# A fused token mixer, scan and mixture of experts: w3 as the stationary operand for pairs of experts

## Chip, cores and metric

One core of one Trainium2 chip. The time is the device time of one execution of the program, in microseconds (us); the median of three runs stands for a kernel.

## What is computed

For each of 16 items, from an image `x[b]` (64 channels, 128 x 128) and 128 text tokens:

1. *Tokens.* A 32 x 32 grid of queries is sampled from the image. Each query and each of 8 points has a learned offset; the image is sampled bilinearly there, projected to keys and values, and the query attends over its 8 points. This gives 1024 tokens of 64 channels, and the text tokens are appended: 1152 tokens.
2. *Scan.* A complex linear recurrence over the 16 items (the items are its time axis), added to the tokens.
3. *Mixture of experts (FFN).* After a layer norm, a gate of 16 logits picks two experts per token, and

```
dispatch = the two gate weights of a token, zero for its other 14 experts
hidden   = silu(x @ w1[e]) * (x @ w2[e])        (64 -> 128, all 16 experts)
out      = h + sum over e of dispatch[:, e] * (hidden @ w3[e])   (128 -> 64)
```

All experts are computed for all tokens. The result is 16 x 1152 x 64 floats.

## The kernel before

Each engine runs a list of pieces in an order written out by hand-planned strings (`ORDER`: one letter is one piece of an item, and neighbouring items overlap). Semaphores tie the engines together.

*Token part of an item.* PE transposes the image (A1, L715, four 128 x 128 transposes to a piece) and interpolates the queries (A2, L728, which puts 32 weight columns at each of four column positions of the array). Table rows go to DRAM. POOL gathers the points by indirect DMA (G, L574: 32 pieces of two gathers), and after each piece clears a small tile `rest` `RESTS` = 2 times (L581). DVE weights the corners (D1, `wsam`, L1053), PE sums them by transposes (D2, L693, eight to a piece) and projects them (D3, L703, two 256-column matmuls to a piece), ACT copies, and DVE does scores and softmax. There are 16 pieces each of D1, D2 and D3 to an item.

*FFN part of an item.* The 1152 tokens are three groups of 384. For a group, one PSUM bank, `bank_p`, serves the transposes P2 and P6, the scan matmuls P3 (L657 with 128 contraction rows, L658 with 64), P4 (L663) and the gate logits P7 (L681). DVE makes the dispatch weights of a group in P8 (`disp`, tokens on partitions, 16 experts on the free axis, L1035 to L1043). A slot is one expert of one group; there are 768 in all:

- X: PE makes h1 and h2 with four fp32r matmuls of 384 columns into three rotating banks `bank_h` (L628, L629); ACT takes the silu of h1 (L787); DVE multiplies it with h2 into `hid` (L964), hidden units on partitions and 384 tokens on the free axis.
- W: PE multiplies three blocks of 128 tokens of `hid`, as the stationary operand, with the 64 columns of `w3[e]` into one of two `bank_o` (L637), tokens on partitions. A float32 matmul stands in the trace as two records, so this is six records.
- Z: DVE adds each block, times the token's dispatch weight, to `ob` (three operations, L975; the first expert starts from `h2`).

After the last expert SP stores `ob`.

Of the kernel before, what the change touches and what calls it, by code (L numbers as in the profile page):

```python
# [56 lines left out]
RESTS = 2  # L57
HB = 4
OFFSET_SCALE = 4.0
# [18 lines left out]
def grid():  # L78
# [44 lines left out]
    ("M2", "sp"): [(i,) for i in range(3)],  # L123
# [26 lines left out]
    ("W", "pe"): [(i, j) for i in range(3) for j in range(16)],  # L150
# [3 lines left out]
    ("Z", "dve"): [(i, j) for i in range(3) for j in range(16)],  # L154
# [3 lines left out]
        "aaaaaaaaaaaaaaaabbbbbbbbcdehiaaaaaaaallmmalaaalmmlalamamabbblbbbbblcmdmelhilmamaalalasmatmualaaawaly",  # L158
        "GmaGmGFGFlGFGFGFGFGlFGmFGmFGFlGFGaFFGaalambGmFbbsltFuFbblbmbbmwclyGdGFGelGFmsGmtFGlFGFuGFGFGlFGmFwmG",
        "FlGFyGFFhGilmGmFlGFGFGFlGFmsGmtFGFulGFGFGFaalGFmGFmwGlFGFyGFGFGFlaGmFGmFGFlGFGFFaGaalmaGmFalGsFtGFuG",  # L160
        "FlGFmGFmwGFalyGFGFaGFaGFlGamFGmFGFlsGFtaGFaGFlaumGFmaGFblbGFbbbGFblwbmbGmFGlFyGFcGFGFdlGFmGFmeGFlGFs",
        "GtFGFGulFhGmiFGmFGlFaaGalFwmGFmGFyGFlGaFGaFaaaGFGFGFGFlsGFtmGFmGFulGFGlFaGFmGFmwGFlGFylGFGmFaGmFaGFl",
        "GFaGlFamGFsmGtFaGlFaGFuFGalGFmbbmGFbbGbFbwbGFblGFylGFcGmFGmFdGFlGFelGFmGFsmGtFGlFGFluhGiFmGFmGFaaGFw",
        "GaFaGFyFGaGFaGaaFGFGFlGFGFlsGFtmGFmGFulGFGlFaGFmGFmwGFlGFylGFGmFaGmFaGFlGFaGFlaGmFsmGtFaGlFaGFuFaGbl",
        "GFmbmGFbbGbFbwbGFblGFylGFcGmFGmFdGFlGFelGFmGFsmGtFGlFGFuhGliFmGFmGFaaGFwGaFaGFyFGaGFaGaaFGFGFlGFGFls",
        "GFtmGFmGFulGFGlFaGFmGFmwGFlGFylGFGmFaGmFaGFlGFaGFalGFmsGmtFaGlFaGFuFaGbblGFmGFmbbGbFbwbGFblGFylGFcGm",
        "FGmFdGFlGFelGFmGFsmGtFGlFGFuhGiFlGFmGFmaaGFwGaFaGFyFGaGFaGaaFGFGFlGFGFlsGFtmGFmGFulGFGlFaGFmGFmwGFlG",
# [12 lines left out]
        "GFlGFylGFGmFaGmFaGFlGFaGFalGFmsGmtFaGlFaGFuFaGblGFmbmGFbbGbFbwbGFblGFylGFcGmFGmFdGFlGFelGFmGFsmGtFGl",  # L180
        "FGFuhGilFGmFGmFaaGFwGaFaGFyFGaGFaGaaFGFGFlGFGFlsGFtmGFmGFulGFGlFaGFmGFmwGFlGFylGFGmFaGmFaGFlGFaGFalG",
        "FmsGmtFaGlFaGFuFaGblGFmbGmFbbGbFbwbGFblGFylGFcGmFGmFdGFlGFelGFmGFsmGtFGlFGFuhGiFlGFmGFmGFwGFGFyFGGFG",
        "FGFGFlGFGFlsGFtmGFmGFulGFGlFmGFGFmwGFlGFyGlFGmFGmFGFlGFGFGFlsGmtmFGFGlFuGFFGGlFmmGFwGFlGFyGFlGFmGFmG",
        "FGlFGFGFsGFtlGFmGFmuGlFGFGFGFwGlFGmFymGFGFGFGFGFGFGFsGFtGFGFuGFGFGFGFwGFGFyGFGFGFGFGFGFGFsGFtGFGFuGF",
        "GFGFGFwGFGFyGFGFGFGFGFGFGFGFGFGFGFGFGFGFGFGFGFGFGFFF",
    ),
    "act": (
        "aaaaaaaaaaaaaaaabcdghaaaaaaaalmmaaaalmmalamamablcmdmgBhlmmaaaalasmatmaaaawalGmyaGmGGGGGGGlGmGmGGBGaG",
        "aalamGmstlmbmwcGydGGlGmsGmtGGgGGGlGmwmGGBGyhGlmGmGGGlGmsGmtGGGGaalGmGmwGGGyGGlaGmGmGGBGaGaalmaGmaGst",
        "GGlGmGmwGaGyGaGaGlGamGmGsGtaGaGlamGmaGBGGlwmbGmGGycGGdlGmGmGGsGtGgGlhGmGmGaaGalwmGmGGByGaGaaaaGGGGls",  # L190
        "GtmGmGGGlaGmGmwGGlGyGmaGmaGGaGlamGsmGtaGBaGGalGmmGGwGbGlGycGmGmdGGlGmGsmGtgGGlhGmGmGaaGwGaBGaGaGyaGa",
        "aGGGGlsGtmGmGGGlaGmGmwGGlGyGmaGmaGGaGlaGmsmGtaGBaGaGlGmmGGwGbGlGycGmGmdGGlGmGsmGtGgGhGlmGmGaaGwGaBGa",
        "GaGyaGaaGGGGlsGtmGmGGGlaGmGmwGGlGyGmaGmaGGaGalGmsGmtaGBaGaGlGmGmGwGbGlGycGmGmdGGlGmGsmGtGgGhGlGmGmaa",
        "GwGaBGaGaGyaGaaGGGGlsGtmGmGGGlaGmGmwGGlGyGmaGmaGGaGaGlsmGtmaGBaGaGlGmGmGwGbGlGycGmGmdGGlGmGsmGtGgGhG",
        "lGmGmaaGwGaBGaGaGyaGaaGGGGlsGtmGmGGGlaGmGmwGGlGyGmaGmaGGaGalGmsGmtaGBaGaGlGmmGGwGbGlGycGmGmdGGlGmGsm",
        "GtGgGhGlGmGmaaGwGaBGaGaayGaGaGGGGlsGtmGmGGGlaGmGmwGGlGyGmaGmaGGaGaGlsmGtmaGBaGaGlGmGmGwGbGlGycGmGmdG",
        "GlGmGsmGtGgGhGlmGmGaaGwGaBGaGaayGGaaGGGGlsGtmGmGGGlaGmGmwGGlGyGmaGmaGGaGalGmsGmtaGBaGaGlGmGmGwGbGlGy",
        "cGmGmdGGlGmGsmGtGgGhGlGmGmaaGwGaBGaGaGyaGaaGGGGlsGtmGmGGGlaGmGmwGGlGyGmaGmaGGaGlaGmsmGtaGBaGaGlGmmGG",
        "wGbGlGycGmGmdGGlGmGsmGtGgGGlhGmGmaaGwGBGaGaaGyaGaaGGGGlsGtmGmGGGlaGmGmwGGlGyGmaGmaGGaGaGlsGmtmaGBaGa",
        "GlGmGmGwGbGlGycGmGmdGGlGmGsmGtgGGhGlGmGmaaGwGaBGaGaayGGaaGGGGlsGtmGmGGGlaGmGmwGGlGyGmaGmaGGaGalGmsGm",  # L200
        "taGBaGaGlGmGmGwGbGlGycGmGmdGGlGmGsmGtGgGhGlGmGmaaGwGaBGaGaayGaGaGGGGlsGtmGmGGGlaGmGmwGGlGyGmaGmaGGaG",
        "alGmsGmtaGBaGaGlGmmGGwGbGlGycGmGmdGGlGmGsmGtGgGhGlGmGmaaGwGaBGaGaGyaGaaGGGGlsGtmGmGGGlaGmGmwGGlGyGma",
        "GmaGGaGalGmsGmtaGBaGaGlGmGmGwGbGlGycGmGmdGGlGmGsmGtGgGhGlGmGmGwGBGGGyGGGGGlsGtmGmGGGlmGGmwGGGlyGmGmG",
        "GGGlsGmtmGGBGGGlmmGwGGGlyGmGmGGGGsGtlGmGmGGGGwGlGmmGyGGBGGGGsGtGGGGGGwGGGyGGGGGGsGtGGGGGGwGGGyGGGGGG",
        "GGGGGGGGGGGG",
    ),
# [996 lines left out]
```

## Time and profile before

| | |
|---|---|
| median of 3 runs | 2320.62 us (2315.28 to 2321.72) |
| profiled execution, its own time | 2306.16 us |
| its span on the core | 2304.3 us |
| mean granted TensorE clock | 0.949 |
| PE, DVE, POOL, ACT busy | 88%, 87%, 73%, 41% of the span |

The profile is of one execution. "Busy" is the time in which an engine had at least one instruction under way; a matmul's end is modelled, so that in a run of matmuls the next one starts before the last one's end is drawn. How often PE can start one is therefore read from the starts, not from the durations. Times in the timeline count from the start of the span.

### The profile page before, as it was taken

What the parts mean: (1) busy time and instruction counts of PE and PEld (TensorE: products, weight loads), DVE (VectorE), ACT (ScalarE), POOL (GpSimd) and SP (SyncE); (2) the same over time, 40 slices, a digit from 0 to 9 for tenths busy, and PEclk for the clock granted to TensorE, in tenths of its full rate; (3) what the DMA queues carried; (4) which work ended last, traced back from release to release, by engine and by line L of the source; (5) the groups of instructions that cost most, each with busy time, mean ns of one, the idle gap of its engine ahead of it and who ended that gap; (6) DMA issues with size and microseconds to landing.
All of it is one profiled execution on the core that took longest, in us unless ns stands there. A gap on an engine that the chain in (4) does not pass through costs nothing.

```text
span 2304.3 us, 46464 instructions
## 1 busy us (share of the span) xinstructions
PE 2034.4 (88%) x15249; PEld 1842.3 (80%) x15249; DVE 1995.7 (87%) x6209; ACT 941.8 (41%) x2040; POOL 1690.9 (73%) x2169
## 2 busy tenths in 40 slices
PE   2468889989899998989999998999999899998889
PEld 1357678888888888888888888888888788888788
DVE  1247899899989999998999999998999999899988
ACT  1224334444444344444434444443444444343333
POOL 0478787888787887878788787878778787878810
PEclk9768999999999999999999999999999999998989
DMA  8766626566553665656455666636466663632200
GB/s 204 219 198 174 180 78 186 158 181 182 141 167 111 174 174 167 183 162 173 112 169 153 169 182 168 177 91 192 135 171 182 169 178 110 178 110 71 69 16 6
DMA packets 363149, 346.84 MB, mean 151 GB/s; under 512 B 49312, under 2 KB 313632, under 8 KB 362784
## 3 DMA queue, kind: packets, MB, share of 16 engines
q1 hardware_dynamic: 313760, 209.59, 33.5%
q0 software_dynamic: 49152, 134.28, 19.7%
q8 instruction: 124, 2.03, 0.4%
q14 instruction: 113, 0.93, 0.1%
HBM read 205.89 MB, written 137.89 MB: 149 GB/s over the span
## 4 chain that ended last, share of the span: by engine, by line
PE 40%; DVE 27%; POOL 17%; issue 11%; DMA 4%; ACT 1%; DVEq 0%; SPq 0%; POOLq 0%
POOL gath L574 11%; PE bank_o L637 10%; PE bank_h L628 6%; PE bank_d L693 6%; PE bank_h L629 6%; PE bank_d L703 5%; DVE ob L975 5%; POOL rest L581 4%; DVE wsam L1053 4%; DMA gath<-table,idx 4%; DVE hid L964 3%; DVE v_sb L1088 2%; DVE v_sb L1081 2%; PE bank_a L715 1%; DVE k_sb L1059 1%
## 5 line engine op out<-in xcount | busy, mean ns | idle before, releaser
L574 POOL DMA_INDIRECT gath<-table,idx x1024 | 1137.7, 1111 | 268.4 <-issue 238.9
L637 PEld LDWEIGHTS bank_o<-w_sb,hid 128*128 128x128 f32 x4608 | 629.8, 197 | 68.7 <-issue 60.7
L637 PE MATMUL bank_o<-w_sb,hid 128*128 128x64 f32 x4608 | 626.4, 274 | 30.4 <-DVE ob L975 29.9
L628 PE MATMUL bank_h<-xsplit,w 128*128 128x384 f32 x1536 | 611.8, 398 | 37.7 <-DVE hid L964 35.5
L787 ACT ACTIVATE silu<-bank_h 128x384 f32<-128x384 f32 x768 | 380.3, 495 | 439.2 <-PE bank_h L629 431.5
L629 PE MATMUL bank_h<-xsplit,w 128*128 128x384 f32 x1536 | 530.3, 345 | 0.0
L975 DVE SCALAR_TENSOR_TENSOR ob<-bank_o,disp,ob 128x64 f32<-128x64 f32 x2160 | 475.4, 275 | 4.8 <-PE bank_o L637 4.4
L581 POOL MEMSET rest<- 1x400 f32 x1024 | 432.3, 422 | 29.6
L964 DVE TENSOR_TENSOR hid<-silu,bank_h 128x384 f32<-128x384 f32 x768 | 420.0, 547 | 25.7 <-ACT silu L787 20.5
L693 PE MATMUL bank_d<-eye,wsam 128*128 128x128 f32 x2048 | 295.1, 291 | 83.8 <-DVE wsam L1053 82.4
L1053 DVE TENSOR_TENSOR wsam<-gath,cw 128x1024 f32<-128x1024 f32 x256 | 311.8, 1218 | 60.6 <-DMA gath<-table,idx 52.1
L628 PEld LDWEIGHTS bank_h<-xsplit,w 128*128 128x128 f32 x1536 | 301.4, 196 | 60.1 <-DVE hid L964 31.1
L693 PEld LDWEIGHTS bank_d<-eye,wsam 128*128 128x128 f32 x2048 | 247.0, 152 | 105.1 <-DVE wsam L1053 101.5
L629 PEld LDWEIGHTS bank_h<-xsplit,w 128*128 128x128 f32 x1536 | 302.1, 197 | 2.8
L703 PE MATMUL bank_d<-w_kv,samT 128*128 128x256 f32 x1024 | 283.2, 400 | 9.3 <-ACT v_sb L824 5.2
L715 PE MATMUL bank_a<-eye,xin 128*128 128x128 f32 x1024 | 174.1, 297 | 86.0 <-DMA xin<-x_dram 39.8
L594 POOL TENSOR_TENSOR lns<-lns,neghalf 128x3 f32<-128x3 f32 x96 | 94.2, 982 | 191.7 <-DVE lns L943 191.4
L839 ACT COPY pixmaj<-bank_a 128x512 f32<-128x512 f32 x256 | 150.2, 587 | 201.2 <-PE bank_a L715 201.0
L715 PEld LDWEIGHTS bank_a<-eye,xin 128*128 128x128 f32 x1024 | 130.6, 159 | 109.5 <-issue 57.9
L703 PEld LDWEIGHTS bank_d<-w_kv,samT 128*128 128x128 f32 x1024 | 184.9, 196 | 41.4 <-issue 18.3
L820 ACT COPY k_sb<-bank_d 128x256 f32<-128x256 f32 x256 | 95.4, 373 | 243.2 <-PE bank_d L703 243.2
L1059 DVE TENSOR_TENSOR k_sb<-k_sb,q_sb 128x256 f32<-128x256 f32 x256 | 107.0, 418 | 89.2 <-ACT v_sb L824 89.1
(142 smaller groups left out, 1865.5 us busy)
## 6 DMA issues: line engine op xcount, KB each, us to landing
table<-pixmaj SPq DMA_DIRECT2D x80, 1024.0 KB, 12.1
xin<-x_dram SPq DMA_DIRECT2D x256, 256.0 KB
table<-pixmaj SPq DMA_DIRECT2D x32, 960.0 KB, 8.5
table<-pixmaj SPq DMA_DIRECT2D x16, 1088.0 KB
gath<-table,idx POOLq DMA_INDIRECT x1024
out_dram<-ob SPq DMA_DIRECT2D x48, 96.0 KB
gath<-w_dram SPq DMA_DIRECT2D x4, 512.0 KB, 8.7
interp_sb<-interp_dram SPq DMA_DIRECT2D x1, 1024.0 KB, 5.6
```

The lines of the kernel that those rows point to most:

```text
L574: pool.indirect_dma_start(out=gath[buf][:, p, :, :].rearrange("p a c -> p (a c)"), out_offset=None, in_=table[par], in_offset=bass.Indirec ...
L581: nc.gpsimd.memset(rest[:], 0.0).then_inc(rested, 1)
L628: mm(bank[:, 0:GC], w12[:, e, which, 0, :], xsplit[gp][:], start=True, stop=False)
L629: mm(bank[:, 0:GC], w12[:, e, which, 1, :], xsplit[gp][:], start=False, stop=True).then_inc(ready, 1)
L637: last = mm(bank_o[n % 2][:, C * k:C * (k + 1)], hid[:, n % HB, 128 * k:128 * (k + 1)], w3_sb[:, e, :], start=True, stop=True)
L693: last = mm(bank_d[:, 128 * (2 * f + pair):128 * (2 * f + pair + 1)], wsam[:, corner, 2 * pair:2 * pair + 2, :].rearrange("p n c -> p (n c)"),
L703: last = mm(bank_d[:, 256 * i:256 * (i + 1)], samT[:, 2 * f + i, :], w_kv[:], start=True, stop=True)
L715: last = mm(bank_a[:, 128 * r:128 * (r + 1)], xin[u % 2][:, HW * (4 * (c % 2) + r):HW * (4 * (c % 2) + r + 1)], eye[:], start=True, stop=T ...
L787: nc.scalar.activation(silu[e % 2][:], bank_h[r][:, 0:GC], ACT.Silu).then_inc(silu_done, 1)
L964: tt(hid[:, n % HB, :], silu[e % 2][:], bank_h[r][:, 0:GC], ALU.mult).then_inc(hid_done, 1)
L975: stt(ob[gp][:, k, :], bank_o[n % 2][:, C * k:C * (k + 1)], disp[gp][:, k, e:e + 1], (ob[gp] if e else h2[g])[:, k, :], ALU.mult, ALU.add) ...
L1053: tt(wsam[:].rearrange("p a n c -> p n a c"), gath[j % GB][:, 4 * f:4 * f + 4, :, :], spread(w, 3, C), ALU.mult).then_inc(weighted, 1)
```

## The change

For a pair of experts, w3 becomes the stationary operand: two float32 matmuls of 384 columns with 64 weight columns each, the even expert into partitions 0 to 63 of `bank_o` and the odd one into 64 to 127. There is one `bank_o` now and a new bank `bank_z`. The pair's output has channels on partitions and tokens on the free axis. It is multiplied there with the dispatch weights, spread over the 64 channels of each half (`wide`), into one of five `scaled` tiles. After four pairs, PE sums these over the pairs by twelve accumulating transposes into `bank_z` (Z), tokens on partitions again, and DVE adds the two column halves to `ob` (M2).

To make `wide`, DVE writes `disp` as a rounded fp32r part and its remainder (`dispr`), PE turns it (P9), ACT copies it (`dispT`, 64 partitions), and for each pair PE multiplies it with a 0/1 matrix `sel` (R, 64 contraction rows, 128 weight columns, fp32r, into `bank_p`) and ACT copies the result to `wide`. P2 of the next group waits for the eighth of these copies, since it writes `bank_p`.

`RESTS` goes from 2 to 1: one clearing of `rest` for each pair of gathers. The orders of all five engines are new. On PE, neighbouring pieces (or the two halves of P3) that use another shape of the array (128 x 128; 64 rows: L658 and R; 64 columns: W; 32 columns: A2) meet 280 times in the order before and 1553 times in the new one. Of the added 1273 meetings, 384 go into a W, and 106 of the W stand right before an R, 52 right behind one.

```diff
-RESTS = 2
+RESTS = 1
 HB = 4
+PAIRS = NE // 2
+HALF = PAIRS // 2
+SB = 5
...
-    ("W", "pe"): [(i, j) for i in range(3) for j in range(16)],
-    ("Z", "dve"): [(i, j) for i in range(3) for j in range(16)],
+    ("M2", "dve"): [(i, j) for i in range(3) for j in range(2)],
+    ("P9", "pe"): [(i,) for i in range(3)],
+    ("P9", "act"): [(i,) for i in range(3)],
+    ("R", "pe"): [(i, j) for i in range(3) for j in range(8)],
+    ("R", "act"): [(i, j) for i in range(3) for j in range(8)],
+    ("W", "pe"): [(i, j) for i in range(3) for j in range(8)],
+    ("W", "dve"): [(i, j) for i in range(3) for j in range(8)],
+    ("Z", "pe"): [(i, j) for i in range(3) for j in range(2)],
...
                     elif kind == "W":
-                        pe.wait_ge(hid_done, n + 1)
-                        wait(pe, eo_added, GT * (n - 1))
+                        pe.wait_ge(hid_done, 2 * n + 2)
+                        wait(pe, eo_scaled, n)
+                        for h in range(2):
+                            last = mm(bank_o[C * h:C * (h + 1), 0:GC], w3_sb[:, 2 * q + h, :], hid[:, (2 * n + h) % HB, :],
+                                      start=True, stop=True)
+                        last.then_inc(eo_ready, 1)
+                    elif kind == "Z":
+                        pe.wait_ge(eo_scaled, n + HALF)
+                        wait(pe, mix_v, 4 * (NGRP * b + g) + 2 * half)
                         for k in range(GT):
-                            last = mm(bank_o[n % 2][:, C * k:C * (k + 1)], hid[:, n % HB, 128 * k:128 * (k + 1)],
-                                      w3_sb[:, e, :], start=True, stop=True)
-                        last.then_inc(eo_ready, 1)
+                            for q in range(HALF):
+                                last = mm(bank_z[:, 128 * k:128 * (k + 1)], scaled[(n + q) % SB][:, 128 * k:128 * (k + 1)],
+                                          eye[:], start=q == 0, stop=q == HALF - 1, is_transpose=True)
+                        last.then_inc(mix_ready, 1)
...
+                    elif kind == "R":
+                        pe.wait_ge(dispT_stored, NGRP * b + g + 1)
+                        if q:
+                            pe.wait_ge(wide_stored, n)
+                        mm(bank_p[:, 0:GC], sel[:, 128 * q:128 * (q + 1)], dispT[:], start=True, stop=True).then_inc(wide_ready, 1)
...
-                        wait(pe, top_s, TOP_N * (NGRP * b + g - 1) + 1)
+                        wait(pe, wide_stored, PAIRS * (NGRP * b + g))
...
+                    elif kind == "R":
+                        act.wait_ge(wide_ready, n + 1)
+                        wait(act, eo_scaled, n - PAIRS + 1)
+                        copy(wide[:, q, :], bank_p[:, 0:GC]).then_inc(wide_stored, 1)
...
-                            stt(ob[gp][:, k, :], bank_o[n % 2][:, C * k:C * (k + 1)], disp[gp][:, k, e:e + 1],
-                                (ob[gp] if e else h2[g])[:, k, :], ALU.mult, ALU.add).then_inc(eo_added, 1)
+                        tt(scaled[n % SB][:], bank_o[:, 0:GC], wide[:, q, :], ALU.mult).then_inc(eo_scaled, 1)
+                    elif kind == "M2":
+                        both = bank_z[:, 0:GC].rearrange("p (k h c) -> p k h c", k=GT, h=2)
+                        link(mix, tt(ob[gp][:], both[:, :, 0, :], (ob[gp] if half else h2[g])[:], ALU.add))
+                        mix.inc(tt(ob[gp][:], both[:, :, 1, :], ob[gp][:], ALU.add))
...
+                        link(top, vcopy(dispr[:, :, 0, 0:NE], disp[:]))
+                        tt(dispr[:, :, 1, 0:NE], disp[:], dispr[:, :, 0, 0:NE].bitcast(F32),
+                           ALU.subtract).then_inc(disp_done, 1)
```

## Rows read from the trace of the kernel before

**Rows 1.** The page's part 1: busy time, share of the span and instructions of each engine.
```profile
PE 2034.4 (88%) x15249; PEld 1842.3 (80%) x15249; DVE 1995.7 (87%) x6209; ACT 941.8 (41%) x2040; POOL 1690.9 (73%) x2169
```

**Rows 2.** Windows, eight steady items, then the FFN-only end: each engine's busy us.
```profile
720.00:1872.00 1152.00, 1066.93 (x8139) 974.78 (x8139) 1064.61 (x3340) 502.30 (x1096) 914.91 (x1161) 0.97 0.57 159
...
2205.00:2304.00 99.00, 88.20 (x589) 83.82 (x587) 85.53 (x324) 32.82 (x68) 3.40 (x4) 0.93 0.02 5
```

**Rows 3.** The page's part 5, costliest groups: count, busy us, mean ns, idle before.
```profile
L574 POOL DMA_INDIRECT gath<-table,idx x1024 | 1137.7, 1111 | 268.4 <-issue 238.9
...
L637 PE MATMUL bank_o<-w_sb,hid 128*128 128x64 f32 x4608 | 626.4, 274 | 30.4 <-DVE ob L975 29.9
L628 PE MATMUL bank_h<-xsplit,w 128*128 128x384 f32 x1536 | 611.8, 398 | 37.7 <-DVE hid L964 35.5
...
L975 DVE SCALAR_TENSOR_TENSOR ob<-bank_o,disp,ob 128x64 f32<-128x64 f32 x2160 | 475.4, 275 | 4.8 <-PE bank_o L637 4.4
L581 POOL MEMSET rest<- 1x400 f32 x1024 | 432.3, 422 | 29.6
L964 DVE TENSOR_TENSOR hid<-silu,bank_h 128x384 f32<-128x384 f32 x768 | 420.0, 547 | 25.7 <-ACT silu L787 20.5
```

**Rows 4.** Waits of PE and DVE in the eight steady items: us in total, times, longest.
```profile
PE bank_d L693 <- DVE wsam L1053: 33.1, 37, 2.0
PE bank_h L628 <- DVE hid L964: 16.9, 20, 1.4
...
PE bank_o L637 <- DVE ob L975: 15.8, 29, 2.1
```

**Rows 5.** Timeline of PE at the end: start us, us to the last modelled end.
```profile
2260.49 0.78 PE L637 MATMUL bank_o<-w_sb,hid 128*128 128x64 f32 x6
2261.07 0.42 PE L628 MATMUL bank_h<-xsplit,w 128*128 128x384 f32 x1
2261.33 0.34 PE L629 MATMUL bank_h<-xsplit,w 128*128 128x384 f32 x1
2261.51 0.33 PE L628 MATMUL bank_h<-xsplit,w 128*128 128x384 f32 x1
2261.68 0.34 PE L629 MATMUL bank_h<-xsplit,w 128*128 128x384 f32 x1
2261.85 0.78 PE L637 MATMUL bank_o<-w_sb,hid 128*128 128x64 f32 x6
```

**Rows 6.** The chain that ended last, steady items: start us, us on the chain.
```profile
1062.13 0.44 PE bank_a L715 x4
...
1121.34 0.61 PE bank_o L637 x6
...
1122.28 0.86 PE bank_d L703 x4
1123.85 0.64 PE bank_p L657 x2
1124.49 0.84 PE bank_p L658 x2
1125.33 0.81 PE bank_o L637 x6
1126.90 0.87 PE bank_d L693 x8
```

**Rows 7.** The tile `bank_o`: durations min/median/max, first and last start.
```profile
L637 PE MATMUL bank_o<-w_sb,hid x4608: 217/275/447, 209.7 to 2301.0; 128*128 128x64 f32 x192
```

**Rows 8.** Timeline of PE around the column-tiled matmuls of L728.
```profile
1094.59 0.78 PE L637 MATMUL bank_o<-w_sb,hid 128*128 128x64 f32 x6
1095.30 0.65 PE L728 MATMUL bank_a<-pixmaj,interp_sb 128*32 128x64 f32 x32
1095.88 0.45 PE L628 MATMUL bank_h<-xsplit,w 128*128 128x384 f32 x1
1096.16 0.34 PE L629 MATMUL bank_h<-xsplit,w 128*128 128x384 f32 x1
```

**Rows 9.** Groups by form: small DVE and ACT operations (columns as in rows 3).
```profile
L804 ACT CAST xsplit<-bank_p 128x384 fp32r<-128x384 f32 x48 | 23.3, 486 | 37.4 <-PE bank_p L672 35.5 <-issue 1.9
...
L999 DVE TENSOR_TENSOR h<-bank_p,h_sb 128x192 f32<-128x192 f32 x48 | 16.7, 347 | 0.7 <-PE bank_p L663 0.6
...
L1043 DVE TENSOR_TENSOR disp<-disp,pick 128x48 f32<-128x48 f32 x48 | 10.1, 211 | 1.7
```

More of the change, by code:

```diff
@@ L122 @@
     ("L", "sp"): [(i,) for i in range(8)],
-    ("M2", "sp"): [(i,) for i in range(3)],
+    ("M2", "dve"): [(i, j) for i in range(3) for j in range(2)],
+    ("O", "sp"): [(i,) for i in range(3)],
     ("P1", "dve"): [(i,) for i in range(3)],
@@ L163 @@
[L163 to L167, printed above, removed]
@@ L377, in build @@
         pick = sb("pick", [128, GT, NE])
-        disp = [sb(f"disp{i}", [128, GT, NE]) for i in range(2)]
+        disp = sb("disp", [128, GT, NE])
+        dispr = sb("dispr", [128, GT, 2, 2 * NE], F32R)
+        dispT = sb("dispT", [C, GC], F32R)
+        sel = sb("sel", [C, 128 * PAIRS], F32R)
+        wide = sb("wide", [128, PAIRS, GC])
+        scaled = [sb(f"scaled{i}", [128, GC]) for i in range(SB)]
         silu = [sb(f"silu{i}", [128, GC]) for i in range(2)]
@@ L385, in build @@
         bank_p = ps("bank_p")
-        bank_o = [ps(f"bank_o{i}") for i in range(2)]
+        bank_o, bank_z = ps("bank_o"), ps("bank_z")
         const_in = sem("const_in")
@@ new lines, in run @@
+                        n = PAIRS * (NGRP * b + g) + q
+                        pe.wait_ge(hid_done, 2 * n + 2)
[5 more added lines that the diff above has]
+                    elif kind == "Z":
+                        g, half = args
+                        n = PAIRS * (NGRP * b + g) + HALF * half
+                        pe.wait_ge(eo_scaled, n + HALF)
+                        wait(pe, mix_v, 4 * (NGRP * b + g) + 2 * half)
+                        for k in range(GT):
+                            for q in range(HALF):
+                                last = mm(bank_z[:, 128 * k:128 * (k + 1)], scaled[(n + q) % SB][:, 128 * k:128 * (k + 1)],
+                                          eye[:], start=q == 0, stop=q == HALF - 1, is_transpose=True)
+                        last.then_inc(mix_ready, 1)
+                    elif kind == "P9":
+                        g = args[0]
+                        pe.wait_ge(disp_done, NGRP * b + g + 1)
+                        for k in range(GT):
+                            last = mm(bank_p[0:C, 128 * k:128 * (k + 1)],
+                                      dispr[:, k, :, :].rearrange("p a e -> p (a e)").bitcast(F32), eye[:],
+                                      start=True, stop=True, is_transpose=True)
+                        last.then_inc(dispT_ready, 1)
+                    elif kind == "R":
+                        g, q = args
+                        n = PAIRS * (NGRP * b + g) + q
+                        pe.wait_ge(dispT_stored, NGRP * b + g + 1)
+                        if q:
+                            pe.wait_ge(wide_stored, n)
+                        mm(bank_p[:, 0:GC], sel[:, 128 * q:128 * (q + 1)], dispT[:], start=True, stop=True).then_inc(wide_ready, 1)
@@ L887, in _ @@
                 step(tt(w12[:, :, n, 1, :], raw, w12[:, :, n, 0, :].bitcast(F32), ALU.subtract))
+            step(vcopy(sel[:].rearrange("p (e c) -> p e c", c=C), spread(lnsq[0:C, 0, 0:NE], 2, C)))
+            step(nc.vector.memset(dispr[:].bitcast(F32), 0.0))
             step(vcopy(gate_r[:, 0, :], gate_f[:]))
@@ L1143, in _ @@
             run()
-PHASES_READY = 26
-SETUP_V = 32
+PHASES_READY = 28
+SETUP_V = 34
 OFF_N = 20
@@ L1152 @@
 LN_N = 5
-TOP_N = 10
+TOP_N = 12
 def kernel(**inputs):
@@ L1191 @@
         "ident": np.eye(128, dtype=np.float32),
+        "pick_in": np.concatenate([np.eye(NE), np.zeros((NE, NE))] * 2).astype(np.float32),
         "stack": np.concatenate([np.eye(C, dtype=np.float32)] * 2, 0),
```

227 lines of the change are left out of this document (125 added, 102 removed), and 6 rows, old and new, of the table KINDS.

## The prediction

> **What bounds the kernel now.** I read the page's busy times first, then the windows, the waits, and last the starts of PE's instructions.
>
> PE and DVE are both busy for 88% and 87% of the span [rows 1]. In eight steady items of 144 us each PE is busy for 1066.9 of 1152 us and DVE for 1064.6, 92.4% [rows 2]. POOL has 79% there and ACT 44%. What PE still waits for is mostly DVE: `wsam`, `hid` and `ob` ended 65.8 us of PE's idle time in these items [rows 4]. So two engines stand near their limit, each in a fixed order, and DVE is the one that can't give more: its busy time is real, while PE's holds the drawn tails of matmuls.
>
> How full PE is must be read from starts. At the end of the run, where nothing but FFN is left, a slot takes 1.36 us from one L637 to the next: six L637 records take 0.58 and four X matmuls 0.78 [rows 5]; on the chain L637 has 0.61 [rows 6]. A steady 384-column fp32r matmul starts 0.17 us after the one before [rows 5], a 384-column float32 record takes 0.32 (L657: two in 0.64), a 256-column one 0.215 (L703: four in 0.86), and a 128 x 128 transpose 0.11 (L693: eight in 0.87) [rows 6].
>
> PE's load by these prices, over the run: X 768 x 0.78 = 599; W 768 x 0.61 = 468; D2 256 x 0.87 = 223; D3 256 x 0.86 = 220; A1 256 x 0.44 = 113 [rows 6]; the scan's P3 48 x 1.7 = 81; P2, P4, P6, P7 with 3, 6, 3 and 6 records of 0.11, 48 x 1.98 = 95; A2 and the small offset matmuls about 90. Sum 1889 us. The first W starts at 209.7 [rows 7]; before it PE has some 75 us of this load (an estimate: half an item and more of token work, no FFN). So from 210 to 2304, 2094 us, PE has 1814 us of work: it is packed to 87%, and DVE is the fuller engine.
>
> **What the change does to PE.**
>
> *Removed:* 768 W pieces, 468 us.
>
> *The new W.* Two float32 matmuls of 384 columns are four records of 0.32. One behind the other, a pair takes 1.28 us; if the two column halves run at the same time, 0.64. L728 is the nearest row: 32 records of 64 columns with 32 weight columns, on four column positions, and the next matmul starts 0.58 us after the first of them [rows 8]. At the price of L657 by columns (0.32 x 64/384 = 0.053) they would take 1.7 us one behind the other; 0.58 with a change of shape in it is what four at a time would take (0.43) plus that change. So column positions do run side by side in this kernel, and I take 0.64: 384 x 0.64 = 246 us. Bounds: 0.64 and 1.28.
>
> *R.* One 384-column fp32r matmul, 0.17 [rows 5]: 65 us. *Z.* 96 times twelve transposes, 1152 x 0.11 = 127 us. *P9.* 144 x 0.11 = 16 us.
>
> *Changes of the array's shape.* This is the term that the change's code does not show. L658 has 64 rows. Its two records take 0.84 where L657 with the same columns takes 0.64, and the L637 behind it takes 0.81 where an undisturbed one takes 0.61 [rows 6]: 0.20 us to go into the other shape and 0.20 to come back. L728 says about the same: the L637 before it takes 0.71 from start to start and not 0.58, and behind it the step from L628 to L629 is 0.28 and not 0.17 [rows 8, 5], with 0.15 more inside its own 0.58. Part of the 0.20 is the load of 128 weight columns that nothing covers any more; into W it is 64 columns, and I take 0.15 there. The new order has 1273 such meetings more: 384 x 0.15 + 889 x 0.20 = 235 us. Bounds: 0.10 each (127 us), if the load is covered, and 0.20 each (255 us). The Trainium skill, "TensorEngine Tiling (Array Packing)", Key Properties, says that changing the tiling mode drains TensorE, and gives no price; that agrees with L658, and with no price for it the sum would be 235 us less.
>
> *Sum on PE:* 246 + 65 + 127 + 16 + 235 = 689 added, 468 removed: 221 us more. From the first W on PE has 1814 + 221 = 2035 us of work, and 10 us for R's loop (next part): 2045.
>
> **What it does to the others.** DVE loses 2304 operations on L975, whose busy times are 475.4 for 2160 of them [rows 3], 507 for all. It gains 384 multiplications of the shape of L964 (0.547: 210 us), 192 additions like L999 (0.347: 67 us) and 96 small ones like L1043 (0.211: 20 us) [rows 3, 9]: 210 us less, 13 to an item. It falls from 92% to about 83% of an item. ACT gains 384 + 48 copies of 384 columns at 0.486 [rows 9], 210 us, and comes to half of the span: covered, but it stands in the loop R, copy, next R over `bank_p`. A copy of 0.49 and two handovers of some 0.15 make 0.8 us; the new order has nearly always a W, X or D2 piece between two R, and only 16 times none. I add 10 us for it. If ACT's silu comes before the copy, the loop is 0.5 longer, and PE pays in a part of the 384 places; P2 and all of the next group's scan stand behind the eighth copy. POOL loses 512 clearings of 0.42 [rows 3], 216 us, 13 to an item. In steady items this is cover only, since POOL is at 79%. Before the first W, POOL's gathers are what the rest waits for, and 32 clearings there are 14 us; part is covered, and I take 8: the first W at 202.
>
> **The time.** PE is now the fuller engine. It needs 2045 us if it never waits. How well it is packed is what decides. The fuller engine of before reached 92.4% in the middle [rows 2], which would make it 2213 us; at 100% it is 2045. I take 96%, in the middle, since the second engine is now further away: 2045 / 0.96 = 2130. With 202 in front the span is 2332 us against 2304.3. The profiled execution took 1.9 us more than its span, so 2334; the median of the runs is 0.63% above the profiled one (2320.62 / 2306.16): 2349. I predict 2350 us, 1.3% slower.
>
> **The rivals.**
>
> *A, the forecast:* halves side by side, shape changes paid in full, PE sets the pace. 0.46. Its own range is 92.4% to 98% packing: 2430 to 2305.
>
> *B, faster:* PE as the only full engine waits for next to nothing. The place is the FFN inner loop. What speaks for it: in rows 5 PE goes from slot to slot without a gap, and 66 of its 85 idle us in the eight items were waits for a DVE that now has 210 us less to do [rows 4]. Against: in that same end, 2205 to 2304, PE is drawn busy for 88.2 of 99 us [rows 2]. It decides at 2045 / (2304 - 202) = 97.3% packing: above that the kernel is faster. At 100% the span is 2247, and the run 2263. If the weight load in a shape change is covered as well (127 us instead of 235), it is 2155. 0.27, likeliest 2270.
>
> *C, the halves overlap only in part:* the records of a pair come as first half, first half, second half, second half. If matmuls start in strict order and the second record of a half waits for its first, only the middle two can run together: three steps, 0.96 us, 123 us more: 2168 / 0.96 + 202 = 2460 in the span, 2478 as a run. Against it: the 32 records of L728 would take 16 such steps and one, 0.9 us, and take 0.58 [rows 8]. The Trainium skill, "TensorE: Matmul & The Clock Gate", Part 3, says that matmuls start and end in strict order, which by itself gives the three steps; the trace speaks for the other reading. 0.15.
>
> *D, no overlap:* two halves of 64 columns are not four of 32. 246 us more: 2291 / 0.96 + 202 = 2588, 2606 as a run. 0.05.
>
> *E, the pace is not PE's:* the gathers, ACT or the softmax set it and it stays as it is, about 2320. POOL's 79% and ACT's 44% [rows 2] speak against it. 0.07.
>
> **How the numbers follow.** A measurement of this kernel can tell about 0.3%, 7 us, from no change. Faster by more: all of B, 0.04 of A and 0.01 of E, 0.32. Within: 0.04 of A, 0.05 of E, 0.09. Slower: 0.38 of A, C and D, 0.01 of E, 0.59. The range: down to 2240 it leaves out the end of B (0.07), up to 2490 it leaves out D and the worst of C (0.08). A's own range stands above.
>
> **What the profile after would show.** W as 1536 records of 384 columns on 128 rows x 64 columns; if the halves overlap, the X behind a W starts about 0.7 to 0.8 us after W's first record; with three steps 1.1, with none 1.4. An R between two X moves the X behind it by 0.55 to 0.6, not by 0.17. DVE busy near 1790 us, ACT near 1150, POOL near 1475. PE's idle time under 6% of the steady part, and what ends it no longer mostly DVE. The first W near 202. The prediction would be wrong if shape changes cost far less than 0.20 each, if the order packs PE above 97%, or if R's loop over `bank_p` and ACT holds PE: then PE's idle time would be large and end on `wide`.

## The result and the profile after

The changed kernel took 2340.52 us (median of 4 runs, 2335.05 to 2343.49) beside 2317.95 us for the kernel before (4 runs, 2310.64 to 2321.72) on the same chip: a ratio of 1.0113, with a 95% interval of 1.0077 to 1.0150. It is 1.1% slower; 2350 us and 1.3% were forecast. The span of its profiled execution is 2333.2 us; 2332 was forecast. The 10 us between 2350 and 2340.52 come from the last step of the forecast, from the profiled execution to the median: 0.63% was taken from the kernel before, and it is 0.23% here (2340.52 / 2335.05).

The first part of the page of the changed kernel, the answer to [rows 1]:

```profile
PE 2143.5 (92%) x13857; PEld 1547.0 (66%) x13857; DVE 1849.0 (79%) x4579; ACT 1135.5 (49%) x2472; POOL 1429.5 (61%) x1657
```

PE went up by 109 us, DVE down by 147, ACT up by 194, POOL down by 261 (216 were forecast; 38 of the other 45 are the gathers themselves, 1137.7 us before [rows 3] and 1099.5 now). The page's fourth part is the chain that ended last; here are its shares by engine in the kernel before:

```profile
PE 40%; DVE 27%; POOL 17%; issue 11%; DMA 4%; ACT 1%; DVEq 0%; SPq 0%; POOLq 0%
```

and in the changed one:

```profile
PE 78%; DVE 11%; issue 7%; POOL 3%; ACT 1%; DMA 0%; POOLq 0%; DVEq 0%; ACTq 0%
```

What set the end before was shared between three engines; now it is PE nearly alone. Both parts of the change were needed for that: with one clearing alone PE has 55% of the chain, with the new FFN alone 49% (both under the experiments). The windows of the changed kernel (the same stretches, the end a little later; columns as in [rows 2]):

```profile
720.00:1872.00 1152.00, 1109.17 (x7287) 806.54 (x7286) 971.27 (x2409) 597.34 (x1302) 749.32 (x876) 0.99 0.56 158
...
2230.00:2333.00 103.00, 93.81 (x461) 58.03 (x461) 66.95 (x183) 40.14 (x84) 3.40 (x4) 0.97 0.02 5
```

PE went from 92.6% to 96.3% of this stretch, DVE from 92.4% to 84.3% (83% forecast). What PE still waits for there (answer to [rows 4]):

```profile
PE bank_a L762 <- ACT pixmaj L897: 18.4, 24, 0.8
PE bank_p L676 <- DVE dispr L1113: 6.8, 9, 0.8
PE bank_p L686 <- ACT wide L866: 5.9, 9, 0.7
PE bank_o L659 <- DVE scaled L1031: 5.6, 9, 1.9
PE bank_h L650 <- DVE hid L1024: 3.5, 13, 0.5
```

PE's idle time there is 43 us, 3.7% of the stretch, where under 6% was forecast, and ACT ends more of it than DVE does. The 33.1 us for `wsam` are gone from the top of the list, and `hid` holds PE for 3.5 us instead of 16.9. The costliest groups and the new pieces (columns as in [rows 3]):

```profile
L596 POOL DMA_INDIRECT gath<-table,idx x1024 | 1099.5, 1074 | 279.6 <-issue 237.4
L650 PE MATMUL bank_h<-xsplit,w 128*128 128x384 f32 x1536 | 608.2, 396 | 13.7 <-DVE hid L1024 12.0
L603 POOL MEMSET rest<- 1x400 f32 x512 | 216.1, 422 | 0.2
```

The same by form, for W (L659), R (L686), Z (L669), the copy to `wide` and the multiplication:

```profile
L659 PE MATMUL bank_o<-hid,w_sb 128*64 128x384 f32 x1536 | 336.9, 517 | 16.4 <-DVE scaled L1031 15.4 <-DVE hid L1024 0.8
L686 PE MATMUL bank_p<-dispT,sel 64*128 64x384 f32 x384 | 171.9, 448 | 10.6 <-ACT wide L866 10.6
L669 PE MATMUL bank_z<-eye,scaled 128*128 128x128 f32 x1152 | 145.0, 277 | 0.7 <-DVE scaled L1031 0.7
L866 ACT COPY wide<-bank_p 128x384 f32<-128x384 f32 x384 | 185.0, 482 | 247.3 <-PE bank_p L686 245.5 <-DVE scaled L1031 0.2
L1031 DVE TENSOR_TENSOR scaled<-bank_o,wide 128x384 f32<-128x384 f32 x384 | 212.0, 552 | 32.8 <-PE bank_o L659 27.8 <-DVE top_f L1096 0.4 <-issue 0.3
```

R waited for `wide` 10.6 us in all, and the list of PE's waits over the whole run has this in 16 waits:

```profile
PE bank_p L686 <- ACT wide L866: 10.6, 16, 0.7
```

10 us were forecast for this loop, and 16 is the number of places where the order has nothing between two R. How much PE time a W and an R take is read from starts, near the end of the run (answer to [rows 5]):

```profile
2280.39 0.34 PE L651 MATMUL bank_h<-xsplit,w 128*128 128x384 f32 x1
2280.66 0.44 PE L686 MATMUL bank_p<-dispT,sel 64*128 64x384 f32 x1
2281.03 0.45 PE L650 MATMUL bank_h<-xsplit,w 128*128 128x384 f32 x1
2281.31 0.34 PE L651 MATMUL bank_h<-xsplit,w 128*128 128x384 f32 x1
...
2286.78 0.34 PE L651 MATMUL bank_h<-xsplit,w 128*128 128x384 f32 x1
2287.04 0.87 PE L659 MATMUL bank_o<-hid,w_sb 128*64 128x384 f32 x4
2287.84 0.45 PE L650 MATMUL bank_h<-xsplit,w 128*128 128x384 f32 x1
2288.12 0.34 PE L651 MATMUL bank_h<-xsplit,w 128*128 128x384 f32 x1
```

The X behind a W starts 0.80 us after W's first record: the forecast's "0.7 to 0.8 if the halves overlap", not 1.1 and not 1.4. W itself starts 0.26 after the L651 before it, where 0.17 or 0.18 is undisturbed. From L651 to L651 around the R it is 0.92, and without an R it is 0.35 (L651, L650, L651): 0.57 for a matmul of 0.17, of which 0.40 is the excursion into the 64-row shape and back. The chain of the changed kernel shows the same W next to the old scan matmuls, L704 with 128 rows and L705 with 64 (L657 and L658 before; answer to [rows 6]):

```profile
1034.66 0.80 PE bank_o L659 x4
1035.46 0.84 PE bank_p L704 x2
1036.30 0.84 PE bank_p L705 x2
```

L704, first behind a W, takes 0.84 like L705; undisturbed it was 0.64 [rows 6].

The timeline can also be cut so short that it shows which of a W's four records had started. In the W that is drawn from 1034.59 on, these had started by 1034.60, and these were still under way at 1035.14:

```profile
1034.59 0.54 PE L659 MATMUL bank_o<-hid,w_sb 128*64 128x384 f32 x2
1034.96 0.49 PE L659 MATMUL bank_o<-hid,w_sb 128*64 128x384 f32 x2
```

So the records start two by two. Over all 384 W the median starts are 0, 0.007, 0.374 and 0.380 us, and the next matmul's is 0.796.

W now runs from 200.9, where 202 was forecast, to 2327.5 [rows 7 for before].

**PE's load, summed.** For all that follows I made one sum over each trace. From the first W on, each distance from one PE start to the next is cut to an undisturbed one of its kind (the 30th percentile of all distances with the same two neighbours); the cut distances add up to the load, and what was cut off is the waits, times at the lower clock included. Load over load and waits is the packing. The levels hang on the rule: told apart also by each record's place in its piece, the distances give 1873 and 2029 us, 89.6% and 95.3%. The difference between two kernels hangs on it less, 156 us there and 163 below, and is what the rest of this document uses.

| kernel | load us | waits us | packing |
|---|---|---|---|
| before | 1814 | 277 | 86.8% |
| changed | 1977 | 151 | 92.9% |

### The profile page after: what moved, and what is told of

Same layout as the page of the kernel before. It is cut to its first block, busy times and chain, and to the rows that moved or that the text cites. A ratio compares the mean times of both kernels' runs of the same rounds, so it can differ in the third digit from the quotient of the medians.

```text
span 2333.2 us, 42159 instructions
## 1 busy us (share of the span) xinstructions
PE 2143.5 (92%) x13857; PEld 1547.0 (66%) x13857; DVE 1849.0 (79%) x4579; ACT 1135.5 (49%) x2472; POOL 1429.5 (61%) x1657
## 4 chain that ended last, share of the span: by engine, by line
PE 78%; DVE 11%; issue 7%; POOL 3%; ACT 1%; DMA 0%; POOLq 0%; DVEq 0%; ACTq 0%
PE bank_h L650 13%; PE bank_o L659 11%; PE bank_d L740 10%; PE bank_h L651 10%; PE bank_d L750 10%; PE bank_p L686 6%; PE bank_z L669 5%; PE bank_a L762 3%; POOL gath L596 2%; PE bank_p L705 2%; DVE hid L1024 2%; DVE v_sb L1159 2%; DVE v_sb L1152 1%; PE bank_p L704 1%; PE bank_a L775 1%
## 5 line engine op out<-in xcount | busy, mean ns | idle before, releaser
L596 POOL DMA_INDIRECT gath<-table,idx x1024 | 1099.5, 1074 | 279.6 <-issue 237.4
L650 PE MATMUL bank_h<-xsplit,w 128*128 128x384 f32 x1536 | 608.2, 396 | 13.7 <-DVE hid L1024 12.0
L651 PE MATMUL bank_h<-xsplit,w 128*128 128x384 f32 x1536 | 521.7, 340 | 0.0
L650 PEld LDWEIGHTS bank_h<-xsplit,w 128*128 128x128 f32 x1536 | 292.2, 190 | 141.7 <-issue 96.3
L659 PE MATMUL bank_o<-hid,w_sb 128*64 128x384 f32 x1536 | 336.9, 517 | 16.4 <-DVE scaled L1031 15.4
L866 ACT COPY wide<-bank_p 128x384 f32<-128x384 f32 x384 | 185.0, 482 | 247.3 <-PE bank_p L686 245.5
L740 PE MATMUL bank_d<-eye,wsam 128*128 128x128 f32 x2048 | 281.5, 282 | 21.9 <-DVE wsam L1124 19.2
L651 PEld LDWEIGHTS bank_h<-xsplit,w 128*128 128x128 f32 x1536 | 294.2, 192 | 3.2
L740 PEld LDWEIGHTS bank_d<-eye,wsam 128*128 128x128 f32 x2048 | 234.2, 144 | 77.9 <-DVE wsam L1124 42.9
L1031 DVE TENSOR_TENSOR scaled<-bank_o,wide 128x384 f32<-128x384 f32 x384 | 212.0, 552 | 32.8 <-PE bank_o L659 27.8
L603 POOL MEMSET rest<- 1x400 f32 x512 | 216.1, 422 | 0.2
L762 PEld LDWEIGHTS bank_a<-eye,xin 128*128 128x128 f32 x1024 | 124.3, 150 | 136.8 <-issue 85.2
L878 ACT COPY k_sb<-bank_d 128x256 f32<-128x256 f32 x256 | 95.3, 372 | 182.1 <-PE bank_d L750 182.1
```

The costliest lines, as they stand in the source:

```text
L596: pool.indirect_dma_start(out=gath[buf][:, p, :, :].rearrange("p a c -> p (a c)"), out_offset=None, in_=table[par], in_offset=bass.Indirec ...
L603: nc.gpsimd.memset(rest[:], 0.0).then_inc(rested, 1)
L650: mm(bank[:, 0:GC], w12[:, e, which, 0, :], xsplit[gp][:], start=True, stop=False)
L651: mm(bank[:, 0:GC], w12[:, e, which, 1, :], xsplit[gp][:], start=False, stop=True).then_inc(ready, 1)
L659: last = mm(bank_o[C * h:C * (h + 1), 0:GC], w3_sb[:, 2 * q + h, :], hid[:, (2 * n + h) % HB, :], start=True, stop=True)
L740: last = mm(bank_d[:, 128 * (2 * f + pair):128 * (2 * f + pair + 1)], wsam[:, corner, 2 * pair:2 * pair + 2, :].rearrange("p n c -> p (n c)"),
```

## The experiments

Ratios are to the kernel before on the same chip, with their 95% intervals. Differences in us are differences of ratios times the median of before, some 2315 us; a difference of two such ratios is known to some 10 us. In the cuts of code `...` marks what is left out.

**R on 128 rows.** `sel` and `dispT` get 128 partitions, the upper 64 zeroed once; the same numbers, and 577 meetings of shapes fewer.

```diff
-dispT = sb("dispT", [C, GC], F32R)
-sel = sb("sel", [C, 128 * PAIRS], F32R)
+dispT = sb("dispT", [128, GC], F32R)
+sel = sb("sel", [128, 128 * PAIRS], F32R)
...
+nc.vector.memset(sel[C:128, :].bitcast(F32), 0.0)      # once, in the setup
+nc.vector.memset(dispT[C:128, :].bitcast(F32), 0.0)
```

> The changed kernel with sel and dispT on 128 partitions, the upper 64 zero, so that R no longer changes the shape of the array; nothing else. The changed kernel stands at 1.011 of the kernel before. Theory (PE's load sets the time, and each shape change costs it 0.1 to 0.2 us): 577 of the 1553 shape changes go, some 100 us of PE's load; at the packing that the changed kernel has, 2225 to 2245 us, ratio 0.96 to 0.97, and the kernel becomes faster than before. Rival 1 (the loop R, copy by ACT, next R over bank_p holds PE): the copy and its two handovers stay as they are, 2310 to 2335 us. Rival 2 (PE and DVE hold each other through the fixed order, and PE's load alone doesn't set the time): half of the load comes back as waits, 2280 to 2295 us.

2236.52 us, ratio 0.9669 (0.9639 to 0.9699): 103 us less than the changed kernel, and 3.3% faster than before. The load fell by 104 us, to 1873, the packing stayed (92.5%). That is 0.18 us for each of the 577 meetings. The chain of this kernel:

```profile
1028.70 0.21 PE bank_p L686
1028.91 0.17 PE bank_h L650
...
1029.60 0.80 PE bank_o L659 x4
1030.39 0.37 PE bank_p L686
```

Between pieces of the 128 x 128 shape an R now takes 0.21. Behind a W it still takes 0.37, for there the array does change shape. So the shape changes do cost what the forecast said of an R, and taking away 577 of the 1273 turns the sign.

**W on all 128 weight columns.** The pair's two matmuls use w3 of both experts side by side, 128 weight columns, and add up in `bank_o`; the output is a mixture of the two experts. W then has no shape change and nothing that could overlap.

```diff
-mm(bank_o[C * h:C * (h + 1), 0:GC], w3_sb[:, 2 * q + h, :], hid[...], start=True, stop=True)
+mm(bank_o[:, 0:GC], w3_sb[:, 2 * q:2 * q + 2, :].rearrange("p a c -> p (a c)"), hid[...],
+   start=h == 0, stop=h == 1)
```

> The changed kernel with each of W's two matmuls on all 128 weight columns (w3 of both experts of the pair side by side), accumulated in bank_o; so W changes no shape and cannot overlap with itself. The outputs mix experts; all else is the same work. Theory (the halves overlap: 0.80 us for W, plus about 0.1 in front of it): W takes 4 x 0.32 = 1.28 us, PE's load grows by about 165 us, 2500 to 2530 us, ratio near 1.08. Rival 1 (the halves gain nothing over one array of 128 columns because the shape changes eat it): 2340 us or less. Rival 2 (PE and DVE hold each other, load comes through by half): 2420 us.

2469.81 us, ratio 1.0672 (1.0639 to 1.0705). The load rose by 161 us, where 165 was worked out; the time by 130, and 2469.81 is 30 less than the low end expected: the packing rose to 94.5%. The chain:

```profile
1005.21 0.17 PE bank_h L650
1005.38 0.18 PE bank_h L651
1005.55 1.29 PE bank_o L659 x4
```

**Both halves of W into the same 64 partitions.** The shape of W stays, only the overlap is taken away; the odd experts' products overwrite the even ones' (at the start, one more matmul fills the other half).

```diff
+if n == 0:
+    mm(bank_o[C:128, 0:GC], w3_sb[:, 0, :], hid[:, 0, :], start=True, stop=True)
...
-mm(bank_o[C * h:C * (h + 1), 0:GC], w3_sb[:, 2 * q + h, :], ...)
+mm(bank_o[0:C, 0:GC], w3_sb[:, 2 * q + h, :], ...)
```

> The changed kernel with both matmuls of W written to the same 64 partitions of bank_o (the other half is written once, by the first pair, and then kept): the shape changes stay, the overlap of the two halves is gone. The output of the odd experts lands on the even ones' place and is counted wrongly. Theory (two column halves run fully side by side): W goes from 0.80 to about 1.45 us from its first record to the next matmul, PE's load +246 us, 2580 to 2610 us. Rival (they overlap only in the middle two of four records): W +0.32 us, 2460 to 2480 us. Rival (no overlap now): nothing changes.

One execution, so there is no interval: 2535.67 us, 1.097 of the kernel before. The load rose by 247 us (246 expected), the time by 198 (240 expected at least): the packing went to 95.4%. On its chain a W (L661 here, since two lines were added) takes

```profile
1003.87 1.43 PE bank_o L661 x4
```

1.43 without the overlap, 1.29 without overlap and change, 0.80 with both. The halves overlap fully: 1.43 - 0.80 = 0.63, two records of 0.32. Rivals C and D fall with this. The records now start one by one; the timeline cut short twice shows

```profile
1039.05 0.54 PE L661 MATMUL bank_o<-hid,w_sb 128*64 128x384 f32 x1
1039.42 0.49 PE L661 MATMUL bank_o<-hid,w_sb 128*64 128x384 f32 x1
```

with medians of 0, 0.373, 0.696 and 1.018 us. In one half the second record does not start with the first, so the two that start together in the changed kernel belong to different halves.

**Changed kernel with two clearings per piece of gathers.**

```diff
-RESTS = 1
+RESTS = 2
```

> The changed kernel with RESTS = 2 again, nothing else. Theory (POOL's clearings are cover but for the gathers before the first W): the first W 8 us later or so, the rest hidden, ratio to the kernel before 1.011 to 1.016. Rival 1 (the gathers' pace matters all the way, so that the change lives on the fewer clearings): 15 to 40 us slower than the changed kernel, ratio 1.018 to 1.03. Rival 2 (fewer clearings crowd the transfers and cost time): faster than the changed kernel, ratio under 1.008.

2383.08 us, ratio 1.0297 (1.0263 to 1.0331): 43 us more than with one. I had priced this at 8 us, and that fell. The load on PE is the same (1980 us, 3 more). The chain by engine in this kernel, and its first groups by line:

```profile
PE 49%; POOL 31%; issue 10%; DVE 8%; DMA 1%; ACT 0%; POOLq 0%; DVEq 0%
POOL gath L596 21%; PE bank_h L650 8%; POOL rest L603 8%; PE bank_o L659 7%; PE bank_d L740 7%; PE bank_h L651 6%; PE bank_d L750 6%; PE bank_p L686 4%; PE bank_z L669 3%; POOL lns L616 2%; PE bank_a L762 1%; DVE hid L1024 1%; PE bank_p L705 1%; PE bank_p L704 1%; DVE v_sb L1159 1%
```

POOL is busy for 69% of the span and yet 31% of what set the end: the gathers and their clearings stand on the path for long stretches. This is also the new FFN without the cheaper gathers: 3.0% slower than the kernel before.

**Kernel before with one clearing.** `RESTS` 2 to 1, and nothing else.

> The kernel before with RESTS = 1, nothing else of the change. In the changed kernel the second clearing was worth 1.8% (ratio 1.030 with two, 1.011 with one), which my theory had put at 8 us. Theory now (the gathers of the first items are on the path in either kernel, and POOL is at 79% of the middle of the kernel before): the first W 8 to 12 us earlier, and the same 20 to 40 us in all, ratio 0.983 to 0.991. Rival 1 (the old order is held by DVE in the middle, and the clearings are cover there): only what the front gives, 5 to 12 us, ratio 0.995 to 0.998. Rival 2 (clearings keep the gathers' transfers from crowding the others): ratio 1.00 or above.

2287.6 us, ratio 0.9884 (0.9850 to 0.9918): 27 us. The chain by engine:

```profile
PE 55%; DVE 31%; issue 9%; DMA 2%; POOL 2%; ACT 1%; DVEq 0%; SPq 0%; POOLq 0%
```

POOL's 17% went to 2%. What DVE waited for gathers, over the whole run, in the kernel before

```profile
DVE wsam L1053 <- DMA gath<-table,idx: 52.1, 32, 8.3
```

and with one clearing

```profile
DVE wsam L1053 <- DMA gath<-table,idx: 39.1, 20, 7.5
```

The first W came 6.1 us earlier (203.6), so most of the 27 us came out of the items and not out of the start.

**Kernel before with the gates' contraction on 128 rows.** `g_in` and `xnT` padded with zeros, so that L658 has no shape change.

```diff
-g_in = sb("g_in", [C, 128])
+g_in = sb("g_in", [128, 128])
...
-xnT = sb("xnT", [C, GC])
+xnT = sb("xnT", [128, GC])
...
+nc.vector.memset(g_in[C:128, :], 0.0)      # once, in the setup
+nc.vector.memset(xnT[C:128, :], 0.0)
```

> The kernel before with g_in and xnT on 128 partitions, the upper 64 zero: the second matmul of P3 (L658) no longer changes the shape of the array. That takes 48 x 0.40 = 19 us from PE's load. Theory (DVE is the fuller engine in the kernel before, PE has room): a quarter to a half of it comes through, 5 to 10 us, ratio 0.996 to 0.998. Rival (PE's load sets the time in the kernel before too): all of it and its packing, 20 us, ratio 0.991.

2310.68 us, ratio 0.9986 (0.9963 to 1.0010), 12 runs. The load fell by 17 us; the time fell by 3 us, with an interval from 9 less to 2 more, and can't be told from no change. The 20 us of the rival are outside; the low end of the 5 to 10 expected is not.

**The same on top of R on 128 rows.**

> The changed kernel with R and the second matmul of P3 both on 128 rows: r128 and the edit of b_g128 together. r128 alone stands at 0.967. Theory (PE's load sets the time of the changed kernel): 19 us less load, 17 to 21 us, ratio near 0.959. Rival (with R's shape changes gone PE is no longer the only full engine): 5 to 10 us, ratio 0.963 to 0.965.

2217.06 us, ratio 0.9578 (0.9545 to 0.9612). The same edit took 21 us here, known to some 10 us (load down by 20). So a us off PE's load is worth about a us in the new kernel, as it was with R (103 us for 104), and at most about half of that in the old one. That DVE and POOL stood beside PE on the path there, with 27% and 17% of the chain, is the likely reason; it was not tested by itself.

**And no clearings at all** (`RESTS = 0`).

> rg128 with no clearing at all (RESTS = 0). Theory (the gathers of the first items are on the path, and later ones are covered at one clearing): 10 to 15 us less than rg128, ratio near 0.953. Rival 1 (one clearing is cover enough, only two were too many): the same as rg128 within 5 us. Rival 2 (gathers packed closer crowd the table's and image's transfers): slower than rg128.

2205.08 us, ratio 0.9524 (0.9492 to 0.9557), another 12 us, as expected: the fastest kernel measured here.

**Changed kernel with more for DVE.** For each pair DVE also sums `bank_o` over its 384 columns into a tile that nobody reads, ahead of the multiplication.

```diff
+red(junk[:], bank_o[:, 0:GC].rearrange("p (k c) -> p k c", k=GT), AX_X, ALU.add)
 tt(scaled[n % SB][:], bank_o[:, 0:GC], wide[:, q, :], ALU.mult)
```

> The changed kernel with one more DVE operation to each pair: a sum over bank_o of 384 elements into a tile that nobody reads, in front of the multiplication, so that DVE has about 210 us more to do and stands where it stood before the change (88% of the span). It asks what DVE's relief bought. Theory (PE's load sets the time, and the relief of the second engine buys only denser packing of PE): packing falls from 93% to about 90%, 40 to 80 us more than the changed kernel, 2380 to 2420 us, ratio 1.03 to 1.045. Rival 1 (PE alone counts, DVE is cover): under 15 us more, ratio under 1.018. Rival 2 (DVE's work goes through in full): 200 us more, ratio near 1.10.

2442.36 us, ratio 1.0572 (1.0535 to 1.0609): 106 us more than the changed kernel, for 167 us more of busy DVE:

```profile
PE 2186.8 (90%) x13857; PEld 1559.1 (64%) x13857; DVE 2015.6 (83%) x4963; ACT 1137.6 (47%) x2472; POOL 1426.4 (59%) x1657
```

The direction and the packing (90%) are as expected, the size is more than the 80 us that I gave as the upper end, and DVE came to 83% of the span and not to the 88% aimed at. So DVE's time still counts when PE is the full engine: 0.64 us for each us, at this place, where the extra sum also holds the single `bank_o` 0.43 us longer. The intervals leave 0.56 to 0.71, and the two profiled executions alone (2420.68 and 2335.05 us) give 0.51. How much of it is the longer hold of `bank_o` and how much DVE's time as such is not shown: PE waited for `scaled` 25.3 us in the run, after 15.4, and for `hid` 28.9, after 12.0. The sum over PE's starts gives this kernel some 20 us more load, though PE has nothing more to do: a wait that comes back in most places counts as load in that sum, and its differences are no better than that. TensorE's granted clock in the middle items is 0.97, as before the change, and not 0.99:

```profile
720.00:1872.00 1152.00, 1092.18 (x7043) 784.44 (x7042) 1017.42 (x2509) 575.58 (x1255) 707.46 (x828) 0.97 0.53 149
```

**Kernel before with no clearings and the gates on 128 rows.** The same two edits as the fastest kernel has beside R, on the old FFN.

> The kernel before with no clearing (RESTS = 0) and with g_in and xnT on 128 partitions: the old FFN with both side edits of the fastest version, so that what is left between the two is the new FFN alone. RESTS = 1 gave the kernel before 0.988, g_in on 128 partitions 0.999, and the fastest version stands at 0.952. Theory (DVE at 92% holds the old order; the clearings are worth a little more, with less each time): 2270 to 2285 us, ratio 0.981 to 0.987, so that the new FFN without shape changes in R is worth 3% by itself. Rival (the gain of the fastest version was mostly POOL's): ratio under 0.965.

2276.64 us, ratio 0.9836 (0.9809 to 0.9863). Against it the fastest kernel, with the same clearings and gate matmuls and the new FFN with R on 128 rows, stands at 0.9524: the new FFN with R on 128 rows is worth 3.2% by itself (0.9524 / 0.9836 = 0.968).

## Why the prediction was right, and where it was not

*What held.* PE became the full engine; the array's shape changes, a term that the change's code does not show, were what made it slower, shown by taking 577 of them away (103 us, and the kernel is faster than before); the column halves overlap in full, shown by taking the overlap away (0.63 us of 0.64). R's loop over `bank_p` cost the 10 us forecast.

*The total agrees better than its terms do, and that is luck.* The forecast from the first W on was 2045 us / 0.96 = 2130; the trace has 1977 us / 0.929 = 2128. The smaller load alone would have made 71 us less, the looser packing then made 69 us more. Even the sign rests on this: 1977 us at a packing of 96% would have been some 2277 us as a run, faster than before.

- *The load, 2045 forecast, 1977 measured.* The step that failed is "1273 such meetings more: 235 us". The load rose by 163 us and not by 221. Taking the other terms as forecast, this leaves 177 us for the meetings, 0.14 each. For R's, 0.18 was measured where 0.20 was taken (104 us for 577): 11 of the 58 us too many. For W I counted a meeting twice: X's price of 0.78 holds the step from L628 to L629 of 0.26 instead of 0.17 [rows 5], behind a float32 W as well as behind a changed shape (0.28 now). Whoever prices X so has already paid about 0.09 of the change behind each W, 35 us for 384. That this is the cause is worked out from these rows, not tested by itself, and the last 12 us have no place; they are within what the sum can tell.
- *The packing, 96% forecast, 92.9% measured.* My 96% was the middle between 92.4% and 100%. The 92.4% was a busy share in eight items, while packing by starts was 87% over the run and is 93% now. Part of that rise is the clock: the granted clock in the middle is 0.99 for 0.97 [rows 2], the lower level of 1.2 GHz for about 2% of the time instead of 6%, which by an estimate from these two numbers is worth up to 2 points. The profiled execution had the highest clock of the four, though (0.981 over the run; the others 0.966 to 0.968), so for the median run it is probably less. In the middle items the clock went roughly with the packing: 0.97 again with more for DVE (90%), 0.98 with two clearings, 0.99 in the changed kernel, 1.00 with R on 128 rows and with the full-width W (94.5%). Which of the two drives the other these runs do not show.
- *DVE's relief, 210 us forecast.* The groups' busy times, by which I counted, do differ by 207 us, but DVE's busy time fell by 147. The step that failed is taking a group's busy time for what DVE gets back. The ends of short operations are drawn over the starts of the next ones: all durations on DVE sum to 2355 us before, for 1996 busy. Going through the trace in order, the 2304 of L975 add 445 us to DVE's busy time, 0.19 each for a duration of 0.275; the new operations add 270, and the old ones 28 more than before. So DVE's busy time too holds drawn ends, and not only PE's.
- *POOL's clearings, 8 us forecast, 43 measured in the changed kernel and 27 in the old one.* The step that failed is "in steady items this is cover only, since POOL is at 79%". The busy share said cover; the chain of the kernel before said 17% POOL, and I did not weigh it. This credit is inside the change: without it the new FFN alone, with R on 64 rows, would have been 3.0% slower.
- *The item.* The "eight steady items of 144 us each" are no eight items: 144 is the span over 16. Eight items' gathers, from the fifth on, follow each other at 133.5 us in the kernel before and 136.3 in the changed one, so the stretch of 1152 us holds between eight and nine. No term of the sum used it.

*A check on the account.* From the old kernel to the changed one with two clearings: PE's load rises by 163 us, DVE's busy time falls by 147 us, worth 0.64 x 147 = 94 by the experiment with more for DVE. 163 - 94 = 69 us, and 1.0297 is 69 us. Two numbers that meet so well do so by luck: with 0.51 or 0.71 in place of 0.64 the same working gives 88 or 59 us, and the load edits were worth between nothing and 1.05 us per us, depending on what else stood on the path (0.81 with the full-width W, 0.80 without overlap, 0.99 with R on 128 rows).

*Rival B* asked for a packing above 97.3%, by the load forecast; with the load measured it would have taken 1977 / (2304 - 202) = 94%, and the packing was 92.9%. B was missed by about one point. *Rival C* rests on the Trainium skill, "TensorE: Matmul & The Clock Gate", Part 3, which says that matmuls start and end in strict order. A W would have to take 0.96 + 0.16; it takes 0.80. What failed is not that rule but what I joined to it, that the records come as first half, first half, second half, second half. Two records of different halves start 0.007 us apart, and the other two 0.37 us later: each half's first record, then each half's second. No start here speaks against the strict order. "TensorEngine Tiling (Array Packing)", Key Properties, says that a change of tiling mode drains TensorE: the trace agrees that a change costs, and puts 0.18 us on the whole of it; a drain as such it does not show.

*What stays open:* how much of the 0.14 on average is the drain and how much the weight load that nothing covers. (In the rows of the weight loads, L651's at 1034.16 starts 0.17 us ahead of its matmul, but the one of the W behind it starts at 1034.59 together with its matmul, and so does L704's at 1035.39.) Open too are the meetings of W by themselves, since no run took the shape change from W and left its overlap; and why an extra DVE us costs 0.64 where the expectation was half of that.

## What to carry to other kernels

Count the places where neighbouring matmuls use different shapes of the array, and price them like instructions: 0.18 us each for R's here, more than a whole 384-column fp32r matmul, so padding R's 64-row contraction to 128 rows with zeros took 4.4% off, and the R took no longer for it. Two float32 matmuls with 64 weight columns each, on two column halves, take the time of one, which doubles what PE gets through, if the pieces around them don't force a shape change each time. It is not the number of weight columns alone that makes another shape: the transposes P2 (L695) also stand in the trace as 128*64, and the step into them from L651 is the undisturbed 0.17 (2281.66 to 2281.83). An engine's busy share does not say whether it is cover: read its share of the chain that ended last (POOL, 73% busy and 17% of the chain, gave 27 us back for 216 us of work taken away), and price relief of the second engine as packing, not as nothing.

## What I had not expected of the hardware

- Two column halves run fully together although each float32 matmul is two records and the program has one half's matmul before the other's: the records start in twos, 0.007 us apart, and a W takes 0.80 us with the change of shape, 1.43 in one half.
- With R on 128 rows, half of them zeros, an R costs 0.21 us between full-shape pieces, where with 64 rows it moved the piece behind it by 0.57.
- The granted clock of the same stretch moved with the change: 0.97 before, 0.99 after, and 0.97 once DVE had more to do and PE waited more.
